# A ternary feed-forward layer recast as a pipeline over pairs of tiles, its weights prepared inside the recurrence before it

## What was changed

The feed-forward layer becomes one block that goes over 8 pairs of tiles, with the first half of one pair beside the second half of the pair before it. Each engine's order is fixed in one loop over the pairs. The bias is added by TensorE (a diagonal of inverse scales times the bias rows), as is the layer norm's shift (two rows, mean and one, times gain and shift); ScalarE's silu reads the bank and applies the scale. GpSimd takes the square roots by power, does the gain, and makes the diagonals. One bank holds the first product, and one the shift. Loading and quantising the weights moves into the recurrence, by hooks called in the loop of each engine.

```diff
-def stage_wkv(nc, time_decay, time_first, X, CT, YT, ident, eps):
+def stage_wkv(nc, time_decay, time_first, X, CT, YT, ident, eps, ahead):
...
                     wait(pe, divided, k)
+                    if k == 1:
+                        ahead_pe(pe, above[:, 0:2])
...
                 for k in range(CHUNKS + 1):
                     if k < CHUNKS:
                         exponentials(k)
+                    if k == 0:
+                        act.wait_ge(y_made, 2)
+                    ahead_act(act, k, clip[:, :, :])
...
                     products(k)
+                    if 2 <= k <= 4:
+                        ahead_pool(pool, k - 2)
...
                     if k:
                         divide(k - 1)
+                    if k == 1:
+                        ahead_dve(dve, above[:, 0:2])
...
+        def ahead_act(act, k, scratch):
+            if k == 0:
+                act.wait_ge(in1, 16)
+                nc.scalar.activation(scratch, w1_flat.rearrange("p (k n) -> p k n", k=4), ACT.Abs,
+                                     accum_out=size[:, 0:1]).then_inc(sized, 1)
...
+                nc.scalar.activation(scratch, W2[:, :, :].rearrange("p c (k n) -> p (c k) n", k=2), ACT.Abs,
+                                     accum_out=size[:, 1:2]).then_inc(sized, 1)
+                act.wait_ge(sized, 2)
+            if 2 <= k < 6:
+                piece = slice((k - 2) * HALF, (k - 1) * HALF)
+                act.wait_ge(scaled, 1)
+                nc.scalar.activation(w1_flat[:, piece], w1_flat[:, piece], ACT.Identity, bias=up[:, :],
+                                     scale=scale[:, 0:1]).then_inc(w1_wide, 1)
+                act.wait_ge(w1_wide, k - 1)
+                nc.scalar.activation(q1_flat[:, piece], w1_flat[:, piece], ACT.Sign,
+                                     bias=down_[:, :]).then_inc(w1_ternary, 1)
...
+        def ahead_pe(pe, bank):
+            pe.wait_ge(sized, 2)
+            nc.tensor.matmul(bank, ones[:, :], size[:, :], start=True, stop=True).then_inc(summed, 1)
+            pe.wait_ge(united, 1)
...
+                def widen(n):
+                    g, b = n // GB, n % GB
+                    pe.wait_ge(q_kept, g + 1)
+                    pe.wait_ge(diag_made, n + 1)
+                    wait(pe, silu_done, n)
+                    for k in range(2):
+                        cols = slice(k * HALF, (k + 1) * HALF)
+                        nc.tensor.matmul(z_bank[:, cols], diag[:, n % SLOTS, :], B1[:, cols], start=True, stop=False)
+                        for c in range(CH):
+                            last = nc.tensor.matmul(z_bank[:, cols], qT[:, g % 2, c, b, :], W1T[:, c, cols],
+                                                    start=False, stop=c == CH - 1)
+                    last.then_inc(z_made, 1)
...
+                def lift(n):
+                    pe.wait_ge(lift_kept, n // 2 + 1)
+                    wait(pe, h_normed, n)
+                    for k in range(2):
+                        cols = slice(k * HALF, (k + 1) * HALF)
+                        last = nc.tensor.matmul(hb_bank[:, cols], K2T[:, n // 2 % 2, n % 2, :], shift_gain[:, cols],
+                                                start=True, stop=True)
+                    last.then_inc(hb_made, 1)
+
+                def turn_q2(n):
+                    pe.wait_ge(rounded2, n + 1)
+                    wait(pe, kept2, n)
...
+                def narrow(n):
+                    pe.wait_ge(kept2, n + 1)
+                    wait(pe, y_kept, n)
...
+                for p in range(PAIRS + 1):
+                    if p < PAIRS:
+                        widen(2 * p)
+                    if p:
+                        lift(2 * p - 1)
+                    if p < PAIRS:
+                        widen(2 * p + 1)
+                    if p >= 2:
+                        narrow(2 * p - 3)
+                    if p % 2 == 0 and p + 2 < PAIRS:
+                        turn_back(p + 2)
+                        turn_back(p + 3)
+                    if p % 2 == 1 and p + 1 < PAIRS:
+                        turn_q((p + 1) // 2)
+                    if p < PAIRS:
+                        turn_lift(p)
+                        lift(2 * p)
+                    if p:
+                        turn_q2(2 * p - 2)
+                        turn_q2(2 * p - 1)
+                        narrow(2 * p - 2)
+                narrow(NB - 1)
...
+                for p in range(PAIRS + 1):
+                    if p:
+                        normalise(2 * p - 2)
+                        normalise(2 * p - 1)
+                    if p >= 2:
+                        add(2 * p - 4)
+                    if p % 2 == 0 and p + 2 < PAIRS:
+                        update(p + 2)
+                        update(p + 3)
+                        aggregate(p // 2 + 1)
+                    if p:
+                        measure2(p - 1)
+                    if p % 2 == 1 and p + 1 < PAIRS:
+                        measure((p + 1) // 2)
+                        quantise((p + 1) // 2)
+                    if p < PAIRS:
+                        hidden_stats(p)
+                    if p >= 2:
+                        add(2 * p - 3)
+                    if p:
+                        quantise2(2 * p - 2)
+                        quantise2(2 * p - 1)
...
+                def hidden_roots(p):
+                    part = slice(2 * p, 2 * p + 2)
+                    pool.wait_ge(haggregated, 2 * p + 2)
+                    pool.wait_ge(ready, 1)
+                    nc.gpsimd.tensor_scalar(hrstd[:, part], hmv[:, part, 1], EPS, None, ALU.add).then_inc(hrooted, 1)
+                    pool.wait_ge(hrooted, 2 * p + 1)
+                    nc.gpsimd.tensor_tensor(hrstd[:, part], hrstd[:, part], neg_half[:, 0:2], ALU.pow).then_inc(hrooted, 1)
+                    pool.wait_ge(hrooted, 2 * p + 2)
+                    nc.gpsimd.tensor_tensor(K2[:, part, 1], hmv[:, part, 0], hrstd[:, part], ALU.mult).then_inc(lift_made, 1)
...
+                for p in range(PAIRS + 1):
+                    if p < PAIRS:
+                        silu(2 * p)
+                        silu(2 * p + 1)
+                    if p:
+                        squares(2 * p - 2)
+                        squares(2 * p - 1)
+                    if p % 2 == 0 and p + 2 < PAIRS:
+                        distances(p // 2 + 1)
+                    if p < PAIRS:
+                        gelu(2 * p)
+                        gelu(2 * p + 1)
+                    if p:
+                        widen2(2 * p - 2)
+                        widen2(2 * p - 1)
+                    if p % 2 == 1 and p + 1 < PAIRS:
+                        keep_q((p + 1) // 2)
+                    if p < PAIRS:
+                        keep_lift(p)
+                    if p:
+                        keep_q2(2 * p - 2)
+                        keep_q2(2 * p - 1)
```

More of the change, by code:

```diff
@@ L872, in stage_ternary_ffn @@
[L872 to L885, removed]
@@ L888, in stage_ternary_ffn @@
[L888 to L922, removed]
@@ new lines, in stage_ternary_ffn @@
+        (low, r1, r2, rstd, size1, dq, fac1, dq1, inv1, hrstd, ssq, size2, r3, dq2, fac2) = (
+            s.sb(n, [P, NB]) for n in ("low", "r1", "r2", "rstd", "size1", "dq", "fac1", "dq1", "inv1", "hrstd",
+                                       "ssq", "size2", "r3", "dq2", "fac2"))
+        dist, steps = s.sb("distance", [P, GB, D]), s.sb("steps", [P, GB, D])
+        q, qT = s.sb("q", [P, GB, D], BF16), s.sb("q_turned", [P, 2, CH, GB, T], BF16)
+        diag = s.sb("diag", [P, SLOTS, P])
+        K2, K2T = s.sb("lift", [P, NB, 2]), s.sb("lift_turned", [2, 2, 2, T])
@@ L924, in _, with turn_back @@
+        with nc.Block() as block:
             @block.tensor
             def _(pe):
-                def turn_back(g):
-                    wait(pe, y_added, g - 1)
-                    for b in range(GB):
+                def turn_back(p):
+                    wait(pe, added, p)
+                    wait(pe, lift_kept, p // 2 * 2 - 2)
+                    for i in range(2):
                         for c in range(CH):
-                            last = nc.tensor.transpose(back[g % 2][:, b, c * P:(c + 1) * P], YT[:, c, GB * g + b, :],
-                                                       ident[:, :])
+                            last = nc.tensor.transpose(back[:, i, c * P:(c + 1) * P], YT[:, c, 2 * p + i, :], ident[:, :])
@@ L932, in turn_back, with turn_w1, turn_w2 @@
                     last.then_inc(y_turned, 1)
+                def turn_w1():
+                    for c, bank in enumerate((turn1, turn2)):
+                        for o in range(HC):
+                            last = nc.tensor.transpose(bank[:, o * P:(o + 1) * P], Q1[:, o, c * P:(c + 1) * P], identb[:, :])
+                        last.then_inc(w_turned, 1)
+                def turn_w2():
+                    for o, bank in enumerate((turn1, turn2)):
+                        pe.wait_ge(w_kept, 1 + o)
+                        for c in range(HC):
```

(111 more changed lines are left out.)

399 lines of the change are left out of this document (182 added, 217 removed).

## The program it belongs to

```python
def _L0_ffn_ref(x, w1, b1, ln_g, ln_b, w2, b2):      # x: (16, 128, 256), w1: (1024, 256), w2: (256, 1024)
    def rms_norm(x):
        return x * jax.lax.rsqrt(jnp.mean(x * x, axis=-1, keepdims=True) + EPS)
    def act_quant(x):
        scale = 127.0 / jnp.clip(jnp.max(jnp.abs(x), axis=-1, keepdims=True), 1e-05)
        return jnp.clip(jnp.round(x * scale), -128.0, 127.0) / scale
    def weight_quant(w):
        scale = 1.0 / jnp.clip(jnp.mean(jnp.abs(w)), 1e-05)
        return jnp.clip(jnp.round(w * scale), -1.0, 1.0) / scale
    def bitlinear158(x, w, b):
        return jnp.einsum('bsd,od->bso', act_quant(rms_norm(x)), weight_quant(w)) + b
    h = jax.nn.silu(bitlinear158(x, w1, b1))
    h = jax.nn.gelu(h, approximate=False)
    h = layer_norm(h, ln_g, ln_b)
    return bitlinear158(h, w2, b2)
...
    x = x + _L0_xattn_ref(16, 128, 256, L0_xattn_time_decay, L0_xattn_time_first, _layernorm(x, axis=-1), ctx_2048)
    x = x + _L0_ffn_ref(_layernorm(x, axis=-1), L0_ffn_w1, L0_ffn_b1, L0_ffn_ln_g, L0_ffn_ln_b, L0_ffn_w2, L0_ffn_b2)
```

## Where the time went without the edit

| what | us |
|---|---|
| time, median of 3 runs (1787.21 to 1789.18) | 1788.37 |
| the profiled execution's own time | 1790.3 |
| span of the profile | 1788.5 |
| PE, DVE, ACT, POOL busy over the span | 1407.7, 1065.7, 727.7, 715.4 |
| feed-forward, first block and the first roots (655.3 to 699.7) | 44.4 |
| quantise, first product, silu (699.7 to 740) | 40.3 |
| gelu and statistics (740 to 765) | 25.0 |
| centre, gain, shift, maximum, squares (765 to 820) | 55.0 |
| quantise, second product, add (820 to the last add at 857.3) | 37.3 |

### Profiler output for the unedited kernel

One profiled execution on the slowest core, in us unless ns is written; L12 is line 12 of the kernel. 1 busy time (PEld: TensorE's weight loads), 2 busy tenths in 40 slices (PEclk: granted clock), 3 DMA queues, 4 the chain that ended last, 5 costly groups with the idle time before them and its releaser, 6 DMA issues. The chain is left out here.

```text
span 1788.5 us, 21475 instructions
## 1 busy us (share of the span) xinstructions
PE 1407.7 (79%) x6823; PEld 1059.8 (59%) x6824; DVE 1065.7 (60%) x1531; ACT 727.7 (41%) x1605; POOL 715.4 (40%) x623
## 2 busy tenths in 40 slices
PE   4999999999994553304768888859169999999997
PEld 3889888888984231103422333249147888888886
DVE  5444444444444778889479999778964333333333
ACT  3344444444444553764465454325034332323321
POOL 2332333233211323282066665478833444434332
PEclk8999999999996875757789999889569999999999
DMA  6212011010000020000000000010020101010001
GB/s 197 63 48 48 1 48 47 17 30 0 0 0 0 0 86 0 0 0 0 14 0 1 0 1 0 1 48 1 29 68 1 48 1 48 1 48 0 0 0 47
DMA packets 38216, 42.17 MB, mean 24 GB/s; under 512 B 4880, under 2 KB 34496, under 8 KB 38016
## 3 DMA queue, kind: packets, MB, share of 16 engines
q1 hardware_dynamic: 38144, 41.30, 8.0%
HBM read 39.19 MB, written 2.10 MB: 23 GB/s over the span
## 5 line engine op out<-in xcount | busy, mean ns | idle before, releaser
L2009 POOL TENSOR_TENSOR moe_hidden_rest<-moe_hidden,moe_hidden_head 128x512 fp32r<-128x512 f32 x100 | 129.5, 1295 | 279.4 <-ACT moe_hidden_head L1950 279.4
L360 POOL TENSOR_TENSOR attn_probs<-attn_probs,attn_inverse_sums 128x512 f32<-128x512 f32 x64 | 66.6, 1041 | 352.7 <-DVE attn_inverse_sums L514 352.7
L2123 DVE TENSOR_TENSOR moe_scaled<-moe_silu,moe_value_bank 128x512 f32<-128x512 f32 x88 | 60.5, 687 | 238.0 <-PE moe_value_bank L1849 235.3
L1508 POOL TENSOR_TENSOR s_u<-s_dx,s_b_rows 128x1024 f32<-128x1024 f32 x64 | 151.4, 2368 | 88.9 <-ACT s_b_rows L1479 84.8
L1974 ACT ACTIVATE moe_silu<-moe_gate_bank 128x512 f32<-128x512 f32 x100 | 59.8, 598 | 303.0 <-PE moe_gate_bank L1849 303.0
L1536 DVE TENSOR_TENSOR_SCAN s_h<-s_decay,s_u 128x1024 f32<-128x1024 f32 x64 | 146.1, 2283 | 8.1 <-ACT s_decay L1488 8.0
L1437 PE MATMUL s_y_bank<-s_hc,all_ident 128*128 128x512 f32 x256 | 135.9, 656 | 2.5 <-ACT s_y L1469 1.4
L558 ACT ACTIVATE attn_probs<-attn_s_bank,attn_neg_max 128x128 f32<-128x128 f32 x256 | 90.5, 366 | 66.9 <-DVE attn_neg_max L507 66.9
L531 ACT ACTIVATE attn_probs_turned<-attn_t_bank 128x512 f32<-128x512 f32 x64 | 38.2, 597 | 164.7 <-PE attn_t_bank L398 164.7
L500 DVE TENSOR_SCALAR attn_keys<-attn_k_bank,attn_bk 128x512 f32<-128x512 f32 x64 | 48.0, 751 | 73.7 <-PE attn_k_bank L379 73.7
L1488 ACT ACTIVATE s_decay<-s_delta,s_a 128x508 f32<-128x508 f32 x128 | 82.4, 680 | 6.6 <-DVE s_h L1536 6.6
(11 more groups left out here) (333 smaller groups left out, 4199.4 us busy)
## 6 DMA issues: line engine op xcount, KB each, us to landing
moe_raw<-in_moe_gate SPq DMA_DIRECT2D x5, 640.0 KB, 4.1
moe_raw<-in_moe_value SPq DMA_DIRECT2D x5, 640.0 KB, 5.3
moe_raw<-in_moe_down SPq DMA_DIRECT2D x5, 640.0 KB, 7.4
all_x<-in_x SPq DMA_DIRECT2D x4, 512.0 KB, 5.6
all_y<-in_ctx SPq DMA_DIRECT2D x1, 2048.0 KB, 12.5
attn_codes<-in_L_attn_wq_codes SPq DMA_DIRECT2D x8, 256.0 KB, 2.6
attn_scales<-in_L_attn_wq_scales SPq DMA_DIRECT2D x32, 64.0 KB, 3.2
attn_codes<-in_L_attn_wk_codes SPq DMA_DIRECT2D x8, 256.0 KB, 3.8
```

The source lines that it names most:

```text
L360: nc.gpsimd.tensor_tensor(PR[:, j, :, :], PR[:, j, :, :], RS[:, j, :].unsqueeze(2).to_broadcast([P, GB, T]), ALU.mult).then_inc(probs_made, 1)
L1508: nc.gpsimd.tensor_tensor(u[:, n % RING, :, :].rearrange("p c (b t) -> p c b t", b=GB), dx[:, :, GB * g:GB * g + GB, :], b_rows[:, k % (2 ...
L2009: nc.gpsimd.tensor_tensor(HL[:, r, :], hidden[:, r, :], HH[:, r, :].bitcast(F32), ALU.subtract).then_inc(hl_made, 1)
```

## A guess before measuring

The prediction took one serial loop per pair, not engine load, as the bound: 36 us lead-in, seven turns of 29 (203) and 21 for the last pair, 260 against 202; taking 52 more, plus 6 in the recurrence, it forecast 1846 us (1812 to 1880).

## On the chip

The edit cost 6.0% of the run time.

| what | before, us | after, us |
|---|---|---|
| time, median of 4 runs each, beside each other | 1788.78 (1787.21 to 1790.37) | 1896.12 (1890.9 to 1900.06) |
| ratio, 95% interval | | 1.0598 (1.057 to 1.0626) |
| the profiled execution's own time | 1790.3 | 1895.17 |
| span of the profile | 1788.5 | 1893.4 |
| stages ahead of the recurrence end at | 560.06 | 562.96 |

The kernel is 6% slower. Of the 104.9 us by which the span grew, 98.6 lie in the feed-forward stage and 6.3 in the recurrence. The remaining two differences are in untouched code and cancel: 2.9 more ahead of the recurrence and 2.9 less behind the feed-forward stage.

A forecast was written before the change was run, and what follows sets the result against it.

The forecast's parts named there:

- A turn of the loop: Feed-forward stage: one pair's round through the engines takes about 24 us at full clock, 29 with additions.
- surcharges: Additions to the 24 us turn: VectorE's next-group work brings 26 or 27, a granted clock near 0.8 brings 29.
- The roots: After a pair's statistics: roots on GpSimd, the turn and its copy take about 2.3 us.
- The next group's work: VectorE's measuring, quantising or updating of the next group in the same turn lifts about 24 us to 26 or 27.
- The clock: Feed-forward loop: granted clock near 0.8, with TensorE busy half the time, lifts a turn from 26 or 27 to 29 us.
- To the first pair's statistics: Lead-in of the feed-forward stage, ahead of the seven turns: 36 us.
- The last pair: End of the feed-forward stage, after the seven turns: 21 us, given without separate terms.
- The sum: Feed-forward stage: 260 us against 202, so 58 more at clock 0.8, 40 at full clock; 52 taken.
- The recurrence: About 9 us of ScalarE and 14 of GpSimd work move into it, of which perhaps 6 show.
- The other side: Halves overlap, a turn costs VectorE's 16 us, stage some 165, kernel near 1757 us; faster by over 0.2%: chance 0.15.
- TensorE: two shifts, second half's turns and product, first products with bias: In each turn: shifts 1.9 and 1.7 us, second half 3.7, first products 2.6 to 2.7 and 2.7.
- silu, two squares, table load, two gelus, statistics: In each turn: silu 1.1 us, squares 2.5, table load 1.3, gelus 2.1, statistics 1.7.

## Looking back

### Why the time came out above the forecast

The direction and the mechanism held. The forecast was that a pair makes one round through all four engines, since each engine has a fixed order and there is one bank for the first product and one for the shift, and that this round is far longer than any engine's work. It forecast 1846 us (1812 to 1880), and 1896 was measured, against 1788.8 before. Sizes were off, and the step that failed is the price of one round:

- **A turn of the loop.** 24 us at full clock with some 5 us of surcharges, 29 in all, were forecast, and 33.1 measured as the mean of seven (27.6 to 38.3), which makes 29 of the missing 50 us. Three terms were too small, and the next three points give them.
- **The roots** (GpSimd's square roots of the variances, and the lift: the two rows that the shift reads, turned by TensorE and copied by ScalarE). Forecast at 2.3 us from the statistics to the shift, they took 4.2 on average: 3.0 to 3.4 in three turns, and 4.3 or 5.3 in four, in which GpSimd's two gains (its multiplications by the layer norm's gain, 4.67 us, ahead of the roots in its order) were still running when the statistics were done and VectorE's quantising ran beside the roots. The gains weren't in the sum.
- **The next group's work.** VectorE's measuring, quantising or updating of the next group was to cost 2 to 3 us a turn, and cost 4.3. From a pair's second silu to its statistics the two last turns, without such work, took 8.5 us, as forecast (8.7). Two turns, in which ScalarE waits for VectorE's update, took 12.3, and three, in which VectorE measures and quantises ahead of the statistics, 16.0. In each of these three, 3.4 us are lost in two operations on 128x4 elements, some 1.47 and 2.27 us long, which ended just as GpSimd's two gains did; for the first group, with GpSimd idle, the same two took 0.16 and 0.17.
- **The clock.** "A granted clock near 0.8, with TensorE busy half the time" was to cost 2 to 3 us a turn; in the kernel before the clock had been 0.64 in this stage, and 0.8 was worked out from no run. TensorE was indeed busy for 52% of the turns, and the granted clock was 0.66. The share of busy time didn't tell the clock, and the mean clock doesn't tell its price: with unread products added in TensorE's wait it was 0.82, and the kernel took 1893.7 us. What counts is the clock on the path. TensorE has 11 to 13 us without work in each turn until the lift, or the next group's quantised tile, is there. It begins the next turn at 1.2 GHz (the shift takes 3.77 us), and reaches 2.4 GHz (1.98 us for the same shift) only some 9 to 11 us later, when most of its part is done. Its part of a turn, 12.6 us by the forecast's terms at full clock, took 16.1 on average, 3.5 more.
- **To the first pair's statistics.** 36 us forecast, 36.2 measured.
- **The last pair.** 21 us forecast without its terms, 32.5 measured. The roots took 5.3 of them, and both shifts 3.77 and 3.78 us; the rest of the gap wasn't followed.
- **The sum.** The terms made 58 us more for the stage, and 52 was taken between 40 and 58; 98.6 was measured.
- **The recurrence.** 6 us forecast for the weights' preparation in it, 6.3 measured. ScalarE is busy there for 66.2 us instead of 56.2 and GpSimd for 44.4 instead of 29.9.
- **The other side** (a turn of 16 us, halves overlapping) did not come: VectorE's work in seven turns is 108.4 us, 15.5 per turn, but it waited 104 us in the stage for the shift.

A turn from one pair's statistics to the next, term by term: the one from 803.69 to 836.42, and the mean of the seven with the shortest and the longest.

| term | forecast at full clock, us | this turn, us | mean of seven, us |
|---|---|---|---|
| roots, lift turned and copied | 2.3 | 3.0 | 4.2 (3.0 to 5.3) |
| TensorE: two shifts, second half's turns and product, first products with bias | 12.6 | 17.4 | 16.1 (13.0 to 17.4) |
| silu, two squares, table load, two gelus, statistics | 8.7 | 8.5 | 8.5 |
| waits for VectorE's work on the next group, and ScalarE's distances | in a surcharge of 2 to 3 | 3.8 | 4.3 (0 to 7.5) |
| sum | 24, with surcharges 29 | 32.7 | 33.1 |

The Trainium skill's page "TensorE: Matmul & The Clock Gate", section "HAM oscillation — how this bites in real kernels", describes a loop in which the wait between bursts of matmuls sends the engine back to its lower clock, so that each burst starts slow. The trace agrees: the shift took 3.78 us at 841.70, after a wait of 13.28 us and only a short turn of the lift, and in the turn before it 3.77 us for one tile at 806.66 and 1.98 for the other at 819.30.

**The main cause of the slowdown** is that the pipeline over pairs is in truth one serial loop of 33.1 us per pair through TensorE, ScalarE, VectorE and GpSimd, in which no engine is busy for more than 52% of the time; seven rounds with lead-in and last pair take 300.5 us, where the four passes took 201.9. The largest part of a round is TensorE's 16.1 us, and there the new f32 products for bias and shift weigh most: with their operands alone rounded to bf16, and every order and wait kept, the kernel took 1847.1 us, so that 49 of the 107 us lost are what these two cost in f32 over bf16. That this is their place on the path and not TensorE's load is shown by 66 us of unread products added in the wait, with which the kernel took 1893.7 us, no more than without them. The clock is the second part. When TensorE made the next pair's first product during its wait, the product left the path, but TensorE's part of a turn stayed as long (16.3 us), since the engine now worked at 1.2 GHz throughout in four of seven turns and for the longer part of the others, and the kernel took 1904.7 us. The same order with the wait filled up to the lift by unread products took 1874.5, 30 us less. ScalarE's order is worth 5 to 7 us (1889.0 by the median with the squares ahead of the second silu), and the weights in the recurrence 6.3 by the trace. These parts overlap and don't add up: bf16 operands, the earlier product and a partial fill together gave 1840.1.

What stays open is the remaining half. With bias and shift in bf16 TensorE's part is 10.3 us, but a turn still takes 27.6 us on average, and the stage 253.5. That this is the chain of gelus, statistics, roots and squares, with GpSimd's gains and VectorE's work for the next group in its way, is read from the timeline and wasn't isolated by a run: the roots were not put ahead of the gains, nor the next group's quantising behind the statistics. Nor was it tried whether a second bank for each product, or a greater lag between a pair's halves, would let two turns overlap.

### What to carry to other kernels

Before work is spread over engines in a software pipeline, follow one item through the loop and add the durations between the two places where it meets itself; if every hand-over is needed at once, that sum is the turn, and the busy shares say nothing. Price each TensorE product that follows a wait in such a loop at the lower clock, and take products off VectorE in f32 only where their time isn't on the path: here two shifts per pair cost 3.77 and 1.98 us in f32, and 1.03 and 0.60 in bf16. Moving a product out of the path into a wait can lose more by the clock than it gains, and what stands ahead of the short, urgent operations in an engine's order (here two gains of 4.67 us ahead of the roots, and the next group's quantising ahead of the statistics) belongs in the sum.

### What the runs showed of the hardware

- TensorE's clock took long to rise in this mix of f32 products, bf16 transposes and short waits. In one turn of the changed kernel, after 12.00 us without work, 1.03 us of transposes and another wait of 3.52 us, TensorE worked with short pauses from 806.66 until about 818 us before the full level came. With the next pair's first product moved into the wait, it worked in one turn from 843.68 to 861.1 with pauses of at most some 1.2 us, and both shifts took 3.78 and 3.77 us.
- Its fall could come in the midst of work: after a fill of 9.66 us and 3.81 us of waiting, a small product still ran at 2.4 GHz (0.38 us), and the shift that followed took 3.22 us (in the kernel with unread products in the wait), between the two levels' 1.98 and 3.77. What exactly starts and ends the fall wasn't isolated.
- Small operations of VectorE were stretched while GpSimd multiplied 128x1024 f32 elements, up to the end of GpSimd's operation. GpSimd was at work from 864.46 to 869.11 us with two such multiplications; VectorE's two operations on 128x4 elements at 865.37 and 866.87 took 1.47 and 2.27 us and ended at 866.84 and 869.14, and the same two took 0.16 and 0.17 us (at 675.30 and 675.50) while GpSimd was idle. The other way round, GpSimd's addition on 128x2 elements took 1.10 us beside VectorE's quantising (836.68 to 839.49) and 0.23 elsewhere. That the two engines get into each other's way is read from these coincidences, in three turns of seven alike, and wasn't tested by a run.
- A switch of ScalarE's tables cost 1.28 us and nothing more: the activation behind it began 0.01 us after it. There are 16 such switches in the stage, 20.5 us.
- A product with two rows of contraction (the shift) takes as long as the width and type of its columns ask for: 1.98 us in f32 and 0.60 in bf16 for 1024 columns at 2.4 GHz. The bias in f32, with 128 rows, takes 1.12 and 1.02 us for the two halves of the same columns, so the few rows save next to nothing.
